# Dots of gathered rows on VectorE, eight rows to one product and one sum

### Which function is being tuned?

```python
q = layernorm(h)                             # (tokens, 128)
best_s, indices = top8_of_pair_sums(q)       # per token: 8 heads x 8 rows
w_down = w_down_embed[indices]               # (tokens, 8, 8, 128)
w_up = w_up_embed[indices]
x = einsum('nd,nhkd->nhk', q, w_down)        # the dots: 64 per token
vals = gelu(x) * softmax(best_s)
h = h + einsum('nhk,nhkd->nd', vals, w_up)
```

### What does the change do?

The dots of eight rows are taken by two instructions: a product of the eight rows with the token's vector, repeated eight times, in place, and a sum over the last axis into eight results. A group of 16 rows is so four pieces (product, sum, product, sum) where it was sixteen, and a small step is followed by one of these pieces. The sum waits for its product, and the wait for the second eight gathered rows stands ahead of the third piece. `D_AT` gives the four pieces new places. The counts that other waits use follow.

```diff
-D_AT = (0, 0, 1, 0, 1, 2, 0, 2, 2, 2, 0, 3, 3)
+DOT_ROWS = 8
+PER_DOT = 2 * PAIR // DOT_ROWS
+D_AT = (0, 0, 0, 1, 0, 0, 1, 0, 0, 1, 0, 1, 0)
...
                 def dot(j, f, k):
 
-                    if k % 8 == 0:
-                        dve.wait_ge(rows_in[2 * (j % RING) + k // 8], f * 256 + (j // RING + 1) * 128)
-                    row = gat[:, (j % RING) * PAIR + k, 0:D]
-                    dve.tensor_tensor_reduce(row, x2c[:, j // 4, :], row, 1.0, 0.0, ALU.mult, ALU.add,
-                                             xd[:, j % 2, k:k + 1]).then_inc(dots_done, 1)
+                    k0 = k // 2 * DOT_ROWS
+                    rows = gat[:, (j % RING) * PAIR + k0:(j % RING) * PAIR + k0 + DOT_ROWS, 0:D]
+                    if k % 2 == 0:
+                        dve.wait_ge(rows_in[2 * (j % RING) + k // 2], f * 256 + (j // RING + 1) * 128)
+                        dve.tensor_tensor(rows, rows, x2c[:, j // 4, :].unsqueeze(1).to_broadcast([P, DOT_ROWS, D]), ALU.mult)\
+                            .then_inc(dots_done, 1)
+                    else:
+                        dve.wait_ge(dots_done, (f * NPAIR + j) * PER_DOT + k)
+                        dve.tensor_reduce(xd[:, j % 2, k0:k0 + DOT_ROWS], rows, AX_X, ALU.add).then_inc(dots_done, 1)
...
-                    if k < PAIR:
+                    if k < PER_DOT:
                         dot(j, f, k)
                         dotting[2] = k + 1
...
-                    dve.wait_ge(dots_done, f * PER_UP + (j + 1) * PAIR)
+                    dve.wait_ge(dots_done, (f * NPAIR + j + 1) * PER_DOT)
...
-                        while dotting[2] < min(PAIR, sum(D_AT[:p + 1])):
+                        while dotting[2] < sum(D_AT[:p + 1]):
                             fill()
```

More of the change, by code:

```diff
@@ L94 @@
 DOTS_LAG, UPS_LAG = 5, 6
-assert sum(R_LEAD) + sum(R_EARLY) == 2 * NCH and sum(D_AT) == sum(DIAG_AT) == sum(UP_AT) + sum(UP_LATE) == PAIR
+assert sum(R_LEAD) + sum(R_EARLY) == 2 * NCH and sum(D_AT) == PER_DOT and sum(DIAG_AT) == sum(UP_AT) + sum(UP_LATE) == PAIR
 GELU_C = 2.0 * 0.7978845608028654
@@ L797, in kstep @@
                     dve.wait_ge(pick_dve, tk(ins))
-                dotting = [None, None, PAIR]
+                dotting = [None, None, PER_DOT]
                 def fill():
                     j, f, k = dotting
-                    if k < PAIR:
+                    if k < PER_DOT:
                         dot(j, f, k)
@@ L987, in supertile @@
                         if left:
-                            dve.wait_ge(dots_done, (g - 1) * PER_UP)
+                            dve.wait_ge(dots_done, (g - 1) * NPAIR * PER_DOT)
                         dve.wait_ge(x2_ready, g)
```

### What does the profiler show before the change?

One profiled execution on the slowest core, in us unless ns is written; L12 is line 12 of the kernel. 1 busy time (PEld: TensorE's weight loads), 2 busy tenths in 40 slices (PEclk: granted clock), 3 DMA queues, 4 the chain that ended last, 5 costly groups with the idle time before them and its releaser, 6 DMA issues.

```text
span 9614.5 us, 233473 instructions
## 1 busy us (share of the span) xinstructions
PE 8454.9 (88%) x60756; PEld 4528.6 (47%) x60756; DVE 7610.0 (79%) x35762; ACT 5698.2 (59%) x14000; POOL 6386.8 (66%) x6660
## 2 busy tenths in 40 slices
PE   7899898899898898999889888998989889888883
PEld 3344444444444444444444444444434444444443
DVE  5888888886788888888578888888858888888883
ACT  1566666665466666666456666666636666666662
POOL 0277777776377777777447777777727777777777
PEclk8999999999899999999989999999989999999996
DMA  1133333334133333333323333333323333333333
GB/s 50 33 106 107 104 100 103 100 103 121 53 107 101 105 101 103 105 103 104 103 71 105 105 103 104 105 101 105 104 76 99 104 103 103 104 101 105 101 106 100
DMA packets 373698, 941.76 MB, mean 98 GB/s; under 512 B 112025, under 2 KB 155164, under 8 KB 372252
## 3 DMA queue, kind: packets, MB, share of 16 engines
q0 software_dynamic: 319488, 872.84, 31.9%
q1 hardware_dynamic: 52764, 52.02, 1.7%
HBM read 910.78 MB, written 13.63 MB: 96 GB/s over the span
## 4 chain that ended last, share of the span: by engine, by line
PE 59%; DVE 26%; issue 9%; POOL 4%; ACT 2%; DVEq 0%; DMA 0%; ACTq 0%; POOLq 0%; SPq 0%
PE bank L1189 17%; PE bank L1257 13%; PE bank L1209 9%; DVE mxp L858 9%; PE bank L1295 8%; POOL gathered L475 4%; PE bank L1104 3%; PE bank L1217 3%; DVE gathered L791 3%; PE bank L1054 2%; DVE xd L791 2%; DVE p L941 2%; PE bank L1231 1%; DVE b L934 1%; PE bank L1218 1%
## 5 line engine op out<-in xcount | busy, mean ns | idle before, releaser
L475 POOL DMA_INDIRECT gathered<-in_table,idx x6656 | 6386.6, 960 | 3212.3 <-issue 2006.5
L620 ACT ACTIVATE probs<-bank 128x512 f32<-128x512 f32 x5408 | 3170.1, 593 | 2854.6 <-PE bank L1295 2788.8
L858 DVE TENSOR_REDUCE mxp<-bank 128x1 f32<-128x512 f32 (+1 forms) x5824 | 3539.1, 639 | 1243.5 <-PE bank L1209 1179.1
L1189 PE MATMUL bank<-gathered,diag 128*128 128x128 f32 x13312 | 2644.6, 316 | 164.1 <-ACT diag L579 164.1
L1209 PE MATMUL bank<-key_stack,query_stack 96*128 96x512 bf16 (+1 forms) x5824 | 2106.8, 375 | 731.5 <-DVE mxp L858 635.5
L1189 PEld LDWEIGHTS bank<-gathered,diag 128*128 128x128 f32 x13312 | 1985.6, 204 | 1375.9 <-issue 726.1
L579 ACT ACTIVATE diag<-idf,gv 128x128 f32<-128x128 f32 x6656 | 2355.6, 392 | 116.2 <-DVE gv L837 92.1
L1295 PE MATMUL bank<-query_stack,key_stack 128*128 128x256 bf16 x10816 | 2126.9, 282 | 101.2 <-issue 101.2
L1257 PE MATMUL bank<-probs,values 128*32 128x256 f32 x21632 | 1971.2, 412 | 0.6
L791 DVE CUSTOM_DVE_ANT_0 gathered<-x2c,gathered 128x128 f32<-128x128 f32 x6656 | 1813.1, 282 | 144.9 <-DMA gathered<-in_table,idx 144.8
L1295 PEld LDWEIGHTS bank<-query_stack,key_stack 128*128 128x128 bf16 x10816 | 1057.2, 105 | 402.2 <-ACT probs L620 169.0
(11 more groups left out here) (136 smaller groups left out, 4934.4 us busy)
## 6 DMA issues: line engine op xcount, KB each, us to landing
gathered<-in_table,idx POOLq DMA_INDIRECT x6656
probs<-in_x SPq DMA_DIRECT2D x12, 1008.0 KB, 6.2
slab<-in_x SPq DMA_DIRECT2D x8, 1008.0 KB, 5.3
slab<-in_x SPq DMA_DIRECT2D x8, 952.0 KB, 5.0
hres<-h_rows SPq DMA_DIRECT2D x52, 128.0 KB
out_rows<-ostage SPq DMA_DIRECT2D x104, 64.0 KB
h_rows<-diag SPq DMA_DIRECT2D x24, 256.0 KB, 2.4
gathered<-in_conv_w SPq DMA_DIRECT2D x1, 640.0 KB
```

The lines of the kernel that those rows point to most:

```text
L475: pool.indirect_dma_start(gat[:, (j % RING) * PAIR + k, :], None, table, bass.IndirectOffsetOnAxis(ap=idx[a][:, col:col + 1], axis=0),).th ...
L620: act.activation(probs[:, n % 4, :], XB[n % 3][:, :], ACT.Exp, scale=E ** -0.5)\
L858: dve.tensor_reduce(mxp[:, a, c:c + 1], RB[i % 2][:, 0:CW[c]], AX_X, ALU.max).then_inc(r_free, 1)
L1189: pe.matmul(UP[:, 0:D], diag[:, u % 8, :], gat[:, (j % RING) * PAIR + k, D:2 * D], start=(u % 64 == 0), stop=(u % 64 == 63)).then_inc(up_d ...
```

### How fast was the old version?

| what | value |
|---|---|
| time before, median of 3 | 9606.18 us (9601.73 to 9618.8) |
| the profiled execution's own time | 9616.33 us |
| its span in the trace | 9614.5 us |
| TensorE matmul (PE) busy | 8454.9 us, 88% |
| VectorE (DVE) busy | 7610.0 us, 79% |
| GpSimd (POOL) busy | 6386.8 us, 66% |
| ScalarE (ACT) busy | 5698.2 us, 59% |
| chain that ended last | PE 59%, DVE 26%, issue 9%, POOL 4%, ACT 2% |
| granted TensorE clock, mean | 0.932 |

### Faster or slower?

Change in run time: +14.8%.

The changed kernel takes 11021.02 us (median of 4, 11013.62 to 11042.92) where the kernel before takes 9603.95 us (median of 4 beside it): ratio 1.1477, 95% interval 1.1455 to 1.1499. It is slower by 1417 us, 3.4 us for each of the 416 groups of rows.

A forecast was written before the change was run, and what follows sets the result against it. No single engine was taken as the bound; the chain of waits alternates between TensorE and VectorE. Net up to 2.5 us per head, about a third absorbed, taken as 1.5 us: 625 us over 416 groups, so 10230 us, range 9880 to 10560.

The forecast's parts named there:

- Fewer instructions, more VectorE time: VectorE's dots: four pieces cost 4.6 us where sixteen dots took about 3.5 us, 1.1 us more per 16 rows.
- open latencies: Some six small steps per head that had a dot behind them now show their latency, perhaps another 0.5 us.
- Three pieces at the start of a head: Among a head's first gelu steps, just ahead of the row maxima: about 3.6 us replaces some 0.7 us.
- The fourth piece: Two places after the three pieces among a head's first gelu steps: adds 0.9 us.
- the place is worse than the amount: Pieces ahead of row maxima on the chain were held to cost more than VectorE's extra 1.1 us per 16 rows.
- The wait that comes of it: Chain of waits per head: net up to 2.5 us, taken as 1.5 us; 416 groups make 625 us.
- TensorE's lead over two banks: TensorE at a head's start: its lead should absorb about a third of the net up to 2.5 us.
- the six dots that leave the end of the last head: End of the last head, on VectorE's part of the chain: their removal saves 1.3 us.
- TensorE's work was priced at an unchanged clock: Whole kernel: the 1.5 us per head has no term for slower TensorE matmuls.
- The rival, that TensorE's lead would hide the pieces and leave 9480 us: Head's start: only removed dots count, a few tenths of a microsecond per head; chance of faster 0.08.

### Why was the prediction wrong?

It forecast slower, 10230 us in a range of 9880 to 10560; the time is 11021 us. Direction and mechanism on VectorE were right, and the size was less than half of what came.

**Main cause, as measured.** The product and the sum of eight rows are slower than the eight fused dots they replace (2.26 us against 1.72 us), and they stand as long blocks ahead of row maxima that TensorE waits for; behind such waits TensorE's clock falls, so that it pays a second time. TensorE waits 710 us more for row maxima (635.5 to 1345.6 us), and the same 60756 matmuls take 748 us more (8454.9 to 9203.1 us) with the granted clock down from 0.932 to 0.86.

**Fewer instructions, more VectorE time: right.** The prediction took 1.15 us for a piece of 1024 elements and 0.22 us for a dot, 1.1 us more per 16 rows. In the trace a piece occupies VectorE for 1.13 us and a dot for 0.21 to 0.22 us. With the pieces away from the small steps, going from four fused dots per piece to products and sums moved the ratio to before from 1.0387 to 1.0919, 511 us. With the pieces behind the small steps, the same exchange took the time from 10231 to 11021 us. VectorE's busy time grew by 798 us, 1.9 us per group, where 1.1 us and perhaps 0.5 us for open latencies were forecast: 302 us of it came with the old dots, four at a time, in the new places (7912.4 us busy against 7610.0 us), and the other 496 us, 1.2 us per group, with the product and the sum. A fused dot multiplies and adds in one pass over its elements; the pair makes two passes. The product's 1024 elements cost 1218 ns and the sum's 1215 ns, almost all of it elements: from 128 to 512 elements a product grows from 283 to 692 ns, 1.07 ns each. What the change saves is the part of a dot beyond its elements, and of that little shows: 0.215 us less 128 times 1.07 ns is about 0.08 us, an estimate. By the same 1.07 ns a second pass over a row costs about 0.137 us. The Trainium skill's page "VectorE: DVE Perf Modes", section "The perf-mode tier table (the rule you actually need)", has fp32 `tensor_tensor` and `tensor_reduce` at one element per cycle at best; the trace agrees with 1218 and 1215 ns for 1024. The same page of the Trainium skill, section "The TRN2 errata — SBUF-src ops pay a fixed extra latency per instruction", says that many small tiles pay a fixed latency each and advises tiles of 512 elements or more. In this case that latency is mostly overlapped: a dot's two records last 282 and 83 ns, and the next dot starts after 0.215 us. The single pass was worth more than the tile size.

**Three pieces at the start of a head: right in length, not in rank.** About 3.6 us were forecast for the stretch of the first gelu steps, and 3.78 us were measured, where it had been 0.97 us. The fourth piece lengthens the next gelu stretch by 1.04 us (1.72 us, from 5307.46 to 5309.18, against 0.68 us), forecast 0.9 us. With the old dots, four to a piece, in these places the kernel took 10231 us, 622 us over before; with the products and sums moved away from the small steps it took 10500 us, 521 us less than the change. That the place is worse than the amount, as the prediction had it, is not borne out: moving the pieces away gave back 521 us with products and sums and 247 us with fused dots, and putting fused dots in their place gave back 790 us behind the small steps and 511 us away from them.

**The wait that comes of it: about right.** The prediction netted 1.5 us per group, 625 us in all, after TensorE's lead over two banks. TensorE's direct waits for row maxima grew by 710 us, 1.7 us per group. That the figure came so near is partly luck. It credits 1.3 us per head for the six dots that leave the end of the last head, but only three of them stand on the chain before in the head that was read, the first with 0.28 us and the others so (start us, us):

```profile
4614.26 0.20 DVE gathered L791
4614.47 0.20 DVE gathered L791
4614.72 0.30 DVE x2c L990
```

That is 0.7 us, in a head in which the copy to `x2c` stands too, once in eight heads; at the head start at 5131 us no dot of the last head is on the chain. With a smaller credit the same sum gives more, and the third taken off for TensorE's lead was a guess that no run here measures.

**The step that failed: TensorE's work was priced at an unchanged clock.** The sum held only time that TensorE waits, and took its matmuls as fixed. The trace shows what follows a wait of 1.87 us: 6 us at a granted clock of 0.50, in which eight matmuls take 1.01 us where they took 0.57 us. All matmuls together came to 748 us more, as large a term as the waits, and the forecast had it at nothing. It was tested by adding 5616 unused matmuls to the changed kernel just ahead of the waits: the granted clock came back to 0.929, the kernel's own matmuls to 8431 us (8455 us before), and the time fell to 10578 us, 443 us below the changed kernel, in spite of the added work. Those 443 us should be a lower bound of the clock's share, since the added matmuls take time wherever TensorE did not have to wait; this is argued and not measured. The Trainium skill's page "TensorE: Matmul & The Clock Gate", section "What's actually happening", puts it so that "the default state is throttled, and activity releases the throttle"; the trace agrees, with the fall behind the waits and the return to 1.00 in the busy stretch after. With 710 us of waits and 748 us of matmul time the sum is 1458 us, and the span grew by 1397 us.

**The rival, that TensorE's lead would hide the pieces and leave 9480 us:** refuted; TensorE's waits for row maxima became 1144 instead of 600, the longest 10.4 us instead of 4.2 us.

**What stays open.** Taking four fused dots at a time, at four places of a head and with no piece behind the small steps, costs 372 us by itself (9984 us). Whether that is the coarse pieces, their places or the small steps whose latency now lies open was not separated.

### What carries over to other kernels?

Price a change on VectorE by the distance between the starts of neighbouring instructions and by the elements that stream through, not by instruction counts or by the records' own lengths: sixteen overlapped fused dots of 0.215 us beat four instructions of 1.13 us. Work that is slipped between the steps of a latency-bound chain must be small against the lead of the engine that waits for the chain's neighbours; here single dots of 0.22 us stood there in the faster kernel, and blocks of 0.85 or 1.13 us in the slower ones. Where TensorE is near its limit, look at the granted clock behind an added wait, and price the wait a second time where the matmuls behind it run at the lower clock. In the four changed kernels without added matmuls this second price was 0.44 to 1.05 times the added waits (126 us to 285 us, and 748 us to 710 us).

### What did the runs show of the hardware?

A wait of 1.87 us, with TensorE busy for 6.72 of the 9 us around it, was followed by 6 us at a clock of 0.50. Matmuls that compute nothing of use, put ahead of the waits, raised the granted clock from 0.86 to 0.929 and made the kernel faster by 4% (ratio to before 1.1001 instead of 1.1477). In the kernel before and the four without added matmuls the clock falls as the waits grow: 635.5, 920.6, 1062.7, 1105.7 and 1345.6 us of waiting go with 0.932, 0.918, 0.907, 0.887 and 0.860. The total of the waits does not fix the clock, though: with the unused matmuls ahead of them, waits of 966.7 us went with 0.929, and waits of 1062.7 and 1105.7 us lie only 4% apart where the clock went from 0.907 to 0.887.
